# Folding identity and W into the expert matrices, projecting 32 value heads at a time, and three stack buffers in a decoder layer

## The diff under test

The eight matrices in `s_dram` now start as identity plus W and not as zero, so that an expert's product already holds `x2 + x2 @ W.T`, and as the two weights sum to 1 the sublayer is the weighted sum alone. `zero` is replaced by `fill`: 16 pieces of W (128 x 128) are loaded by SP, four get the identity added by POOL, POOL copies each piece eight times over into half of `x_raw` (under the name `spread`), and SP stores that half, 512 KB, to `s_dram`. Eight fills stand between `split_x(1)` and the load of batch 2's `x`, eight after `split_x(2)`; the load of the next `x` is a step of its own, `load_x`. `x2_w`, `base`, the split of W in `cross` and the addend of the first combination go.

In the attention, values are projected 32 heads at a time, once per batch (512 columns; `v_sb` doubles), there are three stack buffers, `load` stands 2.9 units later, `score_max`, `max_t` and `max_in` 0.8 to 0.9 units later, and the entries and their scatters later and further apart.

```diff
-STACKS = 4
+STACKS = 3
...
-        at += [(t - HR - 4.9 + HR * k / len(s_items), "score_max", r, *s) for k, s in enumerate(s_items)]
-        at += [(t - 4.6, "max_t", r), (t - 3.5, "max_in", r)]
-
-        at += [(t - 23.4, "proj_q", r), (t - 21.2, "proj_k", r), (t - 18.9, "load", r)]
-        if r % 2 == 0:
-            at += [(t - 13.8 + n, "proj_v", r, n) for n in range(TILES)]
+        at += [(t - HR - 4.0 + HR * k / len(s_items), "score_max", r, *s) for k, s in enumerate(s_items)]
+        at += [(t - 3.7, "max_t", r), (t - 2.7, "max_in", r)]
+
+        at += [(t - 23.4, "proj_q", r), (t - 21.2, "proj_k", r), (t - 16.0, "load", r)]
+        if r % PER_BATCH == 0:
+            at += [(t - 13.8 + 1.5 * n, "proj_v", r, n) for n in range(TILES)]
...
-    at += [(1.6 + 1.6 * n, "zero", n) for n in range(ZERO_DMAS + 1)]
-    at += [(19.1, "entry_in", 0), (21.1, "entry_w", 0)]
+    at += [((7.0 if n < 8 else 15.0) + 3 * n, "fill", n) for n in range(PIECES * KC)]
+    at += [(8 * PER_BATCH * b - 33.0, "load_x", b) for b in range(1, B)]
+    at += [(29.1, "entry_in", 0), (31.1, "entry_w", 0)]
     for g in range(CHUNKS // EG):
-        at += [(24.3 + 5 * g, "entry_v", g), (26.7 + 5 * g, "entry_s", g)]
-        at += [(31.3 + 5 * g + n, "scatter", EG * g + n) for n in range(EG)]
+        at += [(34.3 + 9 * g, "entry_v", g), (36.7 + 9 * g, "entry_s", g)]
+        at += [(66.5 + 1.6 * (EG * g + n), "scatter", EG * g + n) for n in range(EG)]
...
-        v_sb = sb("v_sb", [P, 2, TILES, 2 * HR, DK + 1], F32)
+        v_sb = sb("v_sb", [P, 2, TILES, HEADS, DK + 1], F32)
...
+        w_piece = sb("w_piece", [P, 2, ROWS_S], F32)
+        spread = x_raw[:].rearrange("p k t -> p (k t)").rearrange("p (n r e) -> p n r e", n=2, e=E)
...
+            def load_piece(n):
+
+                if n >= 2:
+                    sp.wait_ge(spread_done, n - 1)
+                sp.dma_start(w_piece[:, n % 2], w_t[n // PIECES * P:(n // PIECES + 1) * P, n % PIECES * ROWS_S:(n % PIECES + 1) * ROWS_S]
+                             ).then_inc(w_piece_in[n % 2], 16)
...
+                if kind == "load_x":
+
+                    sp.wait_ge(x_hi_done, r)
+                    sp.wait_ge(x_lo_done, r)
                     sp.wait_ge(x_lo_pool, 1)
-                    sp.dma_start(x_raw[:], x_t[r + 1].rearrange("(k p) t -> p k t", p=P)).then_inc(x_loaded, 16)
+                    for i in range(2):
+                        sp.wait_ge(filled[i], 16 * (r - 1) * PIECES * KC // 4)
+                    sp.dma_start(x_raw[:], x_t[r].rearrange("(k p) t -> p k t", p=P)).then_inc(x_loaded, 16)
...
+                if kind == "fill":
+
+                    if r == 0:
+                        load_piece(0)
+                        load_piece(1)
+                        sp.dma_start(s_dram[D * D:].rearrange("(p b) e -> p (b e)", p=P), c.zeros[:]).then_inc(zeroed, 16)
+                    sp.wait_ge(spread_done, r + 1)
+                    rows = s_dram[r // PIECES * P * D:(r // PIECES + 1) * P * D].rearrange("(p q n) e -> p q n e", p=P, q=PIECES)
+                    sp.dma_start(rows[:, r % PIECES], spread[:, r % 2]).then_inc(filled[r % 2], 16)
+                    if r + 2 < PIECES * KC:
+                        load_piece(r + 2)
...
+                if kind == "fill":
+
+                    half = 1 + 2 * r // (PIECES * KC)
+                    pool.wait_ge(w_piece_in[r % 2], 16 * (r // 2 + 1))
+                    if r // PIECES == r % PIECES:
+                        pool.tensor_tensor(w_piece[:, r % 2], w_piece[:, r % 2], c.id_f[:], ALU.add).then_inc(eye_done, 1)
+                        pool.wait_ge(eye_done, r // PIECES + 1)
+                    pool.wait_ge(x_hi_done, half + 1)
+                    pool.wait_ge(x_lo_done, half + 1)
+                    if r >= 2:
+                        pool.wait_ge(filled[r % 2], 16 * (r // 2))
+                    pool.tensor_copy(spread[:, r % 2], w_piece[:, r % 2].unsqueeze(2).broadcast_to([P, ROWS_S, E])).then_inc(spread_done, 1)
...
     def last_part(b):
-        return rows("x2_w", b) + [("logit_t", b)]
+        return [("logit_t", b)]
...
-                dve.scalar_tensor_tensor(out=slot, in0=yg[:, i % YG, m], scalar=w_top[:, m, i:i + 1], in1=slot if m else base[:, i],
-                                         op0=ALU.mult, op1=ALU.add).then_inc(added, 1)
+                if m == 0:
+                    dve.tensor_scalar(slot, yg[:, i % YG, 0], w_top[:, 0, i:i + 1], None, ALU.mult).then_inc(added, 1)
+                else:
+                    dve.scalar_tensor_tensor(out=slot, in0=yg[:, i % YG, 1], scalar=w_top[:, 1, i:i + 1], in1=slot,
+                                             op0=ALU.mult, op1=ALU.add).then_inc(added, 1)
```

More of the change, by code:

```diff
@@ L321, in _ @@
                     if r == 0:
-                        pool.wait_ge(zeroed, 16 * (ZERO_DMAS + 1))
+                        pool.wait_ge(zeroed, 16)
+                        for i in range(2):
+                            pool.wait_ge(filled[i], 16 * PIECES * KC // 2)
                     else:
@@ L544, in _ @@
                         if kind == "proj_v":
[L545 removed]
+                            mm = pe.matmul(ps[:], xt[:, k, step[2] * P:(step[2] + 1) * P], wt[:, w, k],
                                            start=n == 0, stop=n == len(terms) - 1)
@@ L661, in cross_plan, with cross @@
     return plan
-def cross(nc, c, x, o_dram, ctx_t, wxq_t, wxk_t, bxq, bxk, wo_t, w_t, gate_t, x2_dram, base, logits, g):
+def cross(nc, c, x, o_dram, ctx_t, wxq_t, wxk_t, bxq, bxk, wo_t, gate_t, x2_dram, logits, g):
     plan = cross_plan()
@@ L759, in _ @@
                     sp.dma_start(on_sb[:, b % 2], o_dram[b + 2].rearrange("(i p) f -> p i f", p=P)).then_inc(on_in[b % 2], 16)
-                if kind == "x2_w" and step[2] == TILES - 1 and b + 2 < B:
-                    sp.wait_ge(base_done, TILES * (b + 1))
+                if kind == "logit" and b + 2 < B:
+                    sp.wait_ge(t_hi_done, KC * (turn_no[("x2_t", b)] + 1))
                     sp.wait_ge(x2_stored, 16 * (b + 1))
@@ L838, in _ @@
                     if n >= 2 and k == 0:
-                        last = {"o_t": ("o_proj", TILES - 1), "x1_t": ("mix", TILES - 1), "x2_t": ("x2_w", TILES - 1)}
-                        name, at = last[turns[n - 2][0]]
-                        ub, un = bank_of[(name, turns[n - 2][1], at)]
+                        of, ob = turns[n - 2]
+                        ub, un = bank_of[{"o_t": ("o_proj", ob, TILES - 1), "x1_t": ("mix", ob, TILES - 1), "x2_t": ("logit", ob)}[of]]
                         act.wait_ge(full[ub], un + 1)
@@ L921, in _ @@
                     due = None
-                if kind == "x2_w":
-                    dve.wait_ge(full[bank], nth + 1)
-                    dve.tensor_tensor(base[:, TILES * b + step[2]], ps[bank][:], x_sb[:, b % 2, step[2]], ALU.add).then_inc(base_done, 1)
                 if kind == "logit_t":
@@ L945, in freed @@
                     pe.wait_ge(t_lo_done, KC * turn_no[step[:2]] + step[2] + 1)
-                elif kind == "x2_w":
-                    pe.wait_ge(base_done, TILES * b + step[2] + 1)
                 elif kind == "logit_t":
@@ L986, in _ @@
                         mm = pe.transpose(out[:, i * P:(i + 1) * P], src[:, i, k * P:(k + 1) * P], c.id_f[:])
-                if kind in ("o_proj", "mix", "x2_w"):
+                if kind in ("o_proj", "mix"):
                     i = step[2]
-                    t = turn_no[({"o_proj": "o_t", "mix": "x1_t", "x2_w": "x2_t"}[kind], b)]
+                    t = turn_no[({"o_proj": "o_t", "mix": "x1_t"}[kind], b)]
                     if i == 0:
                         pe.wait_ge(t_hi_done, KC * (t + 1))
-                        pe.wait_ge(w_lo_done, 4 if kind == "x2_w" else 2)
+                        pe.wait_ge(w_lo_done, 2)
                         if kind == "mix":
                             pe.wait_ge(a_lo_done, KC * (b + 1))
-                    right = {"o_proj": (wo_hi, wo_lo), "x2_w": (wf_hi, wf_lo), "mix": (a_hi, a_lo)}[kind]
+                    right = {"o_proj": (wo_hi, wo_lo), "mix": (a_hi, a_lo)}[kind]
                     for m, (s, u, k) in enumerate((s, u, k) for s, u in three for k in range(KC)):
@@ L1014, in _, with experts @@
                 mm.then_inc(full[bank], 1)
-def experts(nc, c, g, s_dram, x2_dram, y_dram, base, logits, out):
+def experts(nc, c, g, s_dram, x2_dram, y_dram, logits, out, out_stored):
     with ExitStack() as ctx:
@@ L1076, in experts @@
             sem("added"), sem("fstat_done"), sem("fagg_done"), sem("fvar_done"), sem("frstd_done"), sem("shift_done"), sem("fin_done"))
-        out_stored = [sem(f"out_stored{i}") for i in range(ACC)]
         block = ctx.enter_context(nc.Block())
```

81 lines of the change are left out of this document (32 added, 49 removed).

## The program it belongs to

```
q, k, v = heads(x @ Wq.T), heads(x @ Wk.T), heads(x @ Wv.T)    # 32 heads of 16
scores  = q.k * 16**-0.5, own and previous block of 128 keys, dist in 0..128
x1 = layernorm(x + (softmax(scores) @ v) @ Wo.T)

query, key = ctx @ Wq2.T + bq, ctx @ Wk2.T + bk
x2 = layernorm(x1 + x1 mixed by softmax(query.key) over the 512 positions)

logits = clip(x2 @ gate_w.T, -50, 50);  the two best of 8 experts per token, rw = softmax
delta_e = (softmax(expert_atom_weights) @ atoms) * sigmoid(importance)   # 4096 entries
out = layernorm(x2 + (x2 @ W.T + sum over the two experts of rw * x2 @ Delta_e.T))
```

## Where the time went without the edit

| what | us |
|---|---|
| median of 3 runs (982.92 to 985.53) | 983.35 |
| the profiled execution, its own time | 983.21 |
| its span (mean granted PE clock 0.895) | 981.3 |
| attention, first score work still to come | 0 to 70 |
| attention, rounds running | 70 to 482 |
| cross | 482 to 729.5 |
| experts: routing, matmuls, combination | 729.5 to 790.5, to 918, to 981.3 |

### Profiler output for the unedited kernel

One profiled execution on the slowest core, in us unless ns is written; L12 is line 12 of the kernel. 1 busy time (PEld: TensorE's weight loads), 2 busy tenths in 40 slices (PEclk: granted clock), 3 DMA queues, 4 the chain that ended last, 5 costly groups with the idle time before them and its releaser, 6 DMA issues. The chain is left out here.

```text
span 981.3 us, 14946 instructions
## 1 busy us (share of the span) xinstructions
PE 758.6 (77%) x5125; PEld 581.5 (59%) x5125; DVE 573.9 (58%) x1988; ACT 336.3 (34%) x590; POOL 167.7 (17%) x164
## 2 busy tenths in 40 slices
PE   5569899999978989898586888898961289999300
PEld 4446576766756657575365777786750268888300
DVE  5366667677674766666158766757539922222275
ACT  4104343343323444345444132212016623333113
POOL 2000000323333100000001010101002243322384
PEclk9779799899999999999889999999985579999755
DMA  8656777676644554450260402011124355555376
GB/s 267 130 111 170 223 180 194 122 168 119 126 74 78 110 110 108 103 101 26 71 220 21 172 22 77 11 43 43 43 73 149 121 151 163 162 170 150 119 229 210
DMA packets 73356, 121.17 MB, mean 123 GB/s; under 512 B 13827, under 2 KB 43267, under 8 KB 70211
## 3 DMA queue, kind: packets, MB, share of 16 engines
q1 hardware_dynamic: 60691, 101.08, 37.9%
q0 software_dynamic: 10288, 18.75, 8.1%
q10 hardware_dynamic: 2304, 0.40, 0.3%
HBM read 75.66 MB, written 44.04 MB: 122 GB/s over the span
## 5 line engine op out<-in xcount | busy, mean ns | idle before, releaser
L438 DVE CUSTOM_DVE_ANT_0 masked<-ps_s,mask 128x256 bf16<-128x256 f32 (+1 forms) x512 | 171.5, 386 | 135.2 <-PE ps_s L561 128.9
L374 ACT ACTIVATE probs<-ps_e 128x512 f32<-128x512 f32 (+1 forms) x256 | 125.3, 544 | 106.7 <-PE ps_e L587 90.8
L561 PE MATMUL ps_s<-k_st,q_st 96*128 96x256 bf16 (+1 forms) x512 | 88.9, 274 | 32.5 <-DVE n_max L438 25.0
L580 PE MATMUL ps_e<-q_st,k_st 99*128 99x256 bf16 (+1 forms) x512 | 94.5, 266 | 5.7 <-DMA q_st<-m_part 5.0
L326 POOL DMA_INDIRECT s_dram<-e_value,e_index x32 | 49.9, 1560 | 261.4 <-DMA s_dram<-zeros 159.2
L1261 DVE TENSOR_TENSOR l_lo<-ps_x,l_hi 128x512 fp32r<-128x512 f32 x39 | 27.0, 691 | 98.6 <-ACT l_hi L1162 98.6
L561 PEld LDWEIGHTS ps_s<-k_st,q_st 96*128 96x128 bf16 x512 | 36.2, 101 | 57.5 <-DVE n_max L438 36.4
L580 PEld LDWEIGHTS ps_e<-q_st,k_st 99*128 99x128 bf16 x512 | 49.0, 101 | 33.4 <-issue 6.0
L623 PE MATMUL ps_o<-probs,v_sb 128*17 128x256 f32 (+1 forms) x1024 | 62.0, 388 | 0.3 <-ACT probs L374 0.3
L1127 POOL DMA_INDIRECT xg<-x_dram,pair_token x39 | 38.8, 995 | 90.5 <-PE ps_x L1310 76.2
L843 ACT ACTIVATE t_hi<-ps_c 128x512 fp32r<-128x512 f32 x48 | 24.8, 614 | 84.0 <-PE ps_c L986 84.0
(11 more groups left out here) (231 smaller groups left out, 1558.9 us busy)
## 6 DMA issues: line engine op xcount, KB each, us to landing
parts_dram<-parts SPq DMA_DIRECT2D x32, 384.0 KB, 2.6
y_dram<-s_raw SPq DMA_DIRECT2D x39, 256.0 KB, 2.0
s_dram<-zeros SPq DMA_DIRECT2D x16, 512.0 KB, 5.2
s_raw<-s_dram SPq DMA_DIRECT2D x16, 512.0 KB, 4.0
k_st<-parts_dram SPq DMA_DIRECT2D x16, 384.0 KB, 5.6
q_st<-parts_dram SPq DMA_DIRECT2D x16, 384.0 KB, 7.5
x_raw<-in_x_t SPq DMA_DIRECT2D x4, 1024.0 KB, 7.7
k_st<-parts_dram SPq DMA_DIRECT2D x16, 256.0 KB, 8.0
```

The source lines that it names most:

```text
L374: act.activation(probs[:, head % SLOTS, c0:c1], ps_e[e % 3][:, 0:c1 - c0], ACT.Exp).then_inc(exp_done, 1)
L438: last = dve.tensor_tensor_reduce(out=masked[:, s % 2, n * width:(n + 1) * width], in0=ps_s[s % 2][:, n * width:(n + 1) * width], in1=mask ...
L561: mm = pe.matmul(ps[:, n * width:(n + 1) * width], q_st[0:ROWS, r % STACKS, h, i * P:(i + 1) * P], k_st[0:ROWS, r % STACKS, h, (i + 1) * P ...
L580: mm = pe.matmul(ps_e[e % 3][:, c0:c0 + width], k_st[0:MROWS, r % STACKS, h, j * P:(j + 1) * P], q_st[0:MROWS, r % STACKS, h, j * P:j * P ...
```

## Timing with the edit

Run time went down by 3.5%.

The changed kernel took 949.85 us (median of 4 runs, 947.9 to 953.59) against 984.44 us before, a ratio of 0.9645 with an interval of 0.9598 to 0.9692. The forecast was 944 us in a range of 928 to 968. The profiled execution took 948.91 us, its span is 946.8, which is 34.5 us shorter than before.

What follows compares the result with a forecast made beforehand. PE's work and waits were taken to bound the attention, the chain of PE, ACT and DVE cross. From 983.2 us, cross gave -31 and the attention's terms -7.7: 944 us, range 928 to 968.

Steps and rivals of the forecast that it cites:

- Cross, batches 0 and 1: In cross, dropping the W product saves 9.4 us less 1.5 for the lower clock: 8 us per batch, 16 in all.
- Cross, batches 2 and 3: At the end of cross, `logit_t(3)` comes 16.8 us earlier, less slow matmul groups at the lower clock: 15 us saved.
- Values, -4.2: In attention, two value tiles ahead of the first stacks' wait put 4.2 us more work into idle time.
- Waits of `o_t`, -4: In attention, `o_t` ahead of `max_t` mostly ends its five waits for `rest`: 4 us saved, of 0 to 6.5.
- for `value`, -2: In attention, less dense entries shorten the one wait for `value`: 2 us saved, of 0 to 3.4.
- Maxima, -3.5: In attention, 2.7 units between the maxima's DMAs and the stack load shorten waits: 3.5 us saved, of 0 to 5.0.
- Three buffers, +4: In attention's last rounds, the stack load of round 15 comes late: 4 us lost, of 0 to 4.4.
- Fills, +2: In attention, POOL's 16 copies for the fills may slow DVE and so PE: 2 us lost.
- too few buffers: Rival, chance 0.06: in attention, stack loads late in rounds 3 to 15; at 4 us each, 992 us.
- POOL: Rival, chance 0.04: POOL's copies in attention hold up DVE wholly, and DVE PE: 38.7 us, giving 981, no change.
- the clock: Rival, chance 0.04: PE's clock stays down all through cross: 44 us, giving 984, no change.
- The attention gives nothing: Rival, chance 0.25: late stack loads beside the fills take back the attention's gains: 957 us, between 954 and 968.

Runs made afterwards that it cites:

- the fold as a whole: Changed kernel with four stack buffers, 16 value heads at a time and the old places of load, score_max, max_t and max_in: 951.86 us, ratio 0.9644.
- the kernel without W: Kernel before, with the product with W and its add left out and matrices still zero-filled: 957.24 us, ratio 0.9700.

## Looking back

### Why the prediction came out as it did

- **Cross, batches 0 and 1: -8 us each.** The pattern of one batch earlier was the right model, its lower clock included. `x2_t(1)` moved by 7.8 us more than `x2_t(0)`, and `x2_t(2)` by 8.1 more again.
- **Cross, batches 2 and 3: -15.** It was 13.0 (32.8 less the 19.8 of `x2_t(2)`). The wait came as computed. The term was mis-sized in the clock: two or three slow matmul groups were charged, while the transposes ran at half pace as well (3.65 us). The run with useless transposes shows it: with the clock up this stretch was 3.6 us shorter. A further 1.1 us was lost ahead of `x2_t(0)`, in a stretch that the sum left out.
- **Values, -4.2: this step failed.** Two tiles do stand ahead of the first stacks, but PE had been waiting 2.5 us for `rest` there and ran at the lower clock behind it; the first score matmul came at 37.86 us, not 38.27, behind a wait of 6.8 us and not of 3. With 16 heads again the kernel was no slower.
- **Waits of `o_t`, -4, and for `value`, -2.** They went entirely (6.5 and 3.4 us). But the step that left the waits for `n_max` at nothing failed: with the new places they rose from 25 to 29.5 us, and those for ACT from 0.7 to 5.5. In sum the rounds from head 0 on became some 10 us shorter, more than these two terms.
- **Maxima, -3.5: wrong in sign.** 5.0 us became 7.6, and head 0 came 5 us later. The cause that the text named was right: the kernel before waited just in the two rounds in which the load went out first. The step that failed is that later places would take the load away from the maxima. They do so only where a buffer makes SP wait, from round 3 on. Round 2's load is held by nothing and hit the first maxima, which now come later.
- **Three buffers, +4.** The wait of round 15 was 4.4 us, and no other round waited; what it costs in time no run shows. What the prediction did not see is that the buffer's wait is what keeps the load behind the maxima: with four buffers, the load at its old place and the same late maxima the kernel lost 71 us.
- **Fills, +2.** About 3 for the copies, by the estimate from the 32 extra ones. A copy took 1.04 us and not 2.42. For the fold as a whole no price is shown: its median was below that of the kernel without W.
- The rivals: too few buffers, POOL and the clock did not decide. "The attention gives nothing" comes nearest to what the runs show in the total, for another reason than late stack loads: the rounds gained some 10 us, and the first maxima took half of it or more back.
- The profiled execution, 948.9 us, lay 4.4 above the sum of 944.5: cross gave 3.3 too little and the attention 2.7, and the experts gained 1.7 that the sum left at nothing. That the attention's part came out so near is luck: a gain in the rounds that was taken too small met a loss at head 0 where the sum had gains, and executions of the same attention lie up to 6 us apart.

### What to carry to other kernels

Work on an engine that covers a wait is worth its length less the wait: of 44.8 us of matmuls 28 to 30 came back, and the place of the same plan where the work is missing already shows beforehand what is left. Where a wait on one queue happens to order DMAs of two queues, a buffer more can remove the order with the wait: look at which transfer overtakes which before a resource is added. And where a cut leaves the tensor engine idle for a few us ahead of a dense stretch, keep it busy with work that is thrown away (5 to 6 us in cross here).

### What the runs showed of the hardware

An idle time of 2.7 us was followed in the changed kernel by two groups of four matmuls at 1.6 to 1.7 us in place of 0.93, and one of 4.8 us by transposes at half pace and two groups at 1.7 to 1.8 us, that is at the lower of the two clock levels. With the same waits filled by transposes the first group behind them took about 1.0 us. Three DMAs of 8 KB issued within a few us of a stack load of 1.5 MB landed up to 6.6 us too late for PE, on another queue than that load (a median of 8.7 us from issue to landing over 16 rounds, and 2.3 where the load went out later). In the kernel before, maxima that went out 0.9 us or more ahead of the load were not waited for. A POOL copy of 128x1024 by broadcast took 1.04 us, where the nearest row before had 2.42 us for a subtraction of that shape.
